# A router's logits from the second attention's query operand, with eight gate columns appended to the output weights

**Trace summary.** How to read it: one execution, slowest core, us unless ns; L and a number is a source line. 1 busy time by engine, 2 the same in 40 slices (tenths; PEclk the granted TensorE clock), 3 DMA queues, 4 the chain that set the end, 5 groups by cost and what they waited for, 6 DMA issues and landing times.

```text
span 516.1 us, 8635 instructions
## 1 busy us (share of the span) xinstructions
PE 481.2 (93%) x3270; PEld 408.4 (79%) x3270; DVE 387.3 (75%) x751; ACT 260.7 (51%) x397; POOL 148.6 (29%) x123
## 2 busy tenths in 40 slices
PE   6999999998999899999998849999999999999991
PEld 4777678896987687777876527988999999999991
DVE  4799999999997869788869785567575675748441
ACT  2667788776854655545645314245434443434120
POOL 4365100010002112022112107224262727264253
PEclk9999999999999999999999969999999999999997
DMA  6423000000000101312211513134454747372031
GB/s 217 144 84 85 8 2 0 1 1 0 2 1 1 42 3 40 123 43 83 70 54 41 180 67 93 32 61 118 136 119 134 151 129 152 103 159 53 1 41 21
DMA packets 37162, 36.06 MB, mean 70 GB/s; under 512 B 6456, under 2 KB 35970, under 8 KB 36994
## 3 DMA queue, kind: packets, MB, share of 16 engines
q1 hardware_dynamic: 30661, 27.65, 17.1%
q0 software_dynamic: 6144, 7.66, 8.9%
q10 hardware_dynamic: 317, 0.21, 0.1%
HBM read 27.70 MB, written 8.39 MB: 70 GB/s over the span
## 4 chain that ended last, share of the span: by engine, by line
PE 61%; DVE 26%; issue 7%; ACT 3%; DMA 2%; POOL 1%; DVEq 0%; ACTq 0%; POOLq 0%
PE PS L1444 13%; PE PS L1445 13%; PE PS L1446 13%; PE PS L1836 5%; PE PS L1778 4%; DVE tmp L1116 4%; DVE hT_lo L1124 4%; DVE tmp L1105 4%; PE PS L1692 4%; PE PS L1467 3%; PE PS L1845 3%; DVE tmp L1093 2%; DVE tmp L1096 2%; DVE xn L985 1%; DVE st L958 1%
## 5 line engine op out<-in xcount | busy, mean ns | idle before, releaser
L1444 PE MATMUL PS<-w_hi,hT_hi 128*128 128x256 f32 x384 | 110.2, 287 | 0.2
L1446 PE MATMUL PS<-w_hi,hT_lo 128*128 128x256 f32 x384 | 108.6, 283 | 0.0
L1445 PE MATMUL PS<-w_lo,hT_hi 128*128 128x256 f32 x384 | 108.6, 283 | 0.0
L929 ACT ACTIVATE tmp<-PS,biasT 128x512 f32<-128x512 f32 (+1 forms) x80 | 43.9, 600 | 111.3 <-PE PS L1446 111.3
L665 POOL DMA_INDIRECT out<-tmp,dst_idx x32 | 56.4, 1762 | 98.6 <-DVE tmp L1400 91.8
L1444 PE MATMUL PS<-xT_hi,w_hi 128*128 128x512 f32 (+1 forms) x224 | 81.1, 362 | 0.4 <-DVE xT_lo L993 0.4
L1445 PE MATMUL PS<-xT_lo,w_hi 128*128 128x512 f32 (+1 forms) x224 | 80.7, 360 | 0.0
L1446 PE MATMUL PS<-xT_hi,w_lo 128*128 128x512 f32 (+1 forms) x224 | 80.4, 359 | 0.0
L1444 PEld LDWEIGHTS PS<-w_hi,hT_hi 128*128 128x128 f32 x384 | 73.5, 191 | 3.4 <-issue 2.3
L1445 PEld LDWEIGHTS PS<-w_lo,hT_hi 128*128 128x128 f32 x384 | 73.5, 191 | 0.9
L1446 PEld LDWEIGHTS PS<-w_hi,hT_lo 128*128 128x128 f32 x384 | 73.5, 191 | 0.0
(11 more groups left out here) (241 smaller groups left out, 873.4 us busy)
## 6 DMA issues: line engine op xcount, KB each, us to landing
w_raw<-in_L_ffn_w SPq DMA_DIRECT2D x72, 256.0 KB, 3.2
residual<-in_x SPq DMA_DIRECT2D x4, 512.0 KB, 5.4
out<-residual SPq DMA_DIRECT2D x3, 512.0 KB, 4.7
normed_rows<-xn SPq DMA_DIRECT2D x3, 512.0 KB, 2.9
kv<-in_L_ffn_b SPq DMA_DIRECT2D x1, 1024.0 KB, 6.4
tmp<-in_L_xattn_Wq SPq DMA_DIRECT2D x2, 256.0 KB, 5.3
out<-residual SPq DMA_DIRECT2D x2, 256.0 KB, 4.1
normed_rows<-xn SPq DMA_DIRECT2D x2, 256.0 KB, 2.3
```

Source lines behind the costliest of these rows:

```text
L929: act.activation(gD[:, G % 2, f, 0:P * n], H[:, G % 2, f, 0:P * n], ACT.Gelu, bias=biasT[:, col:col + 1]).then_inc(e_gelu, 1)
L1444: pe.matmul(o, lh, rh, start=start, stop=False, skip_group_check=skip)
L1445: pe.matmul(o, lh, rl, start=False, stop=False, skip_group_check=skip)
L1446: return pe.matmul(o, ll, rh, start=False, stop=stop, skip_group_check=skip)
```

**Starting point.**

| | before |
|---|---|
| median of 3 runs | 519.07 us (517.28 to 530.43) |
| profiled execution, its own time | 518.06 us |
| its span | 516.1 us |
| TensorE (PE) busy | 481.2 us, 93% |
| VectorE (DVE) busy | 387.3 us, 75% |
| ScalarE (ACT) busy | 260.7 us, 51% |
| GpSimd (POOL) busy | 148.6 us, 29% |
| granted TensorE clock, mean | 0.984 |
| 86 to 118 us (feed-forward): PE, DVE, ACT busy | 31.49, 30.41, 23.98 of 32.00 us |
| 206 to 222 us (second attention): PE, DVE, ACT busy | 15.98, 12.62, 8.88 of 16.00 us |
| 287 to 300 us (behind it): PE, DVE, ACT busy | 9.40, 9.90, 3.20 of 13.00 us |
| 300 to 316 us (dispatch): PE, DVE, ACT busy; clock | 9.99, 12.13, 3.03 of 16.00 us; 0.72 |

**Reference program.**

```python
# LN: layer norm over the 256 columns, no gain and no shift
x = x + tanh(g_xattn[0]) * attention0(LN(x), ctx)
x = x + tanh(g_ffn[0]) * quantised_ffn(LN(x))
x = x + tanh(g_xattn[1]) * (heads(LN(x), ctx) @ Wo + bo)      # 16 heads
xt = LN(x)                                                    # the router's input
logits = xt @ wg                                              # wg: 256 x 8
scores = softmax(logits); gvals, gidx = top_k(scores, 2)
gvals = gvals / gvals.sum(-1)
# position of each choice in its expert by a cumulative count, capacity 512 per expert
disp[e, pos] += xt                                            # rows to their experts
h = gelu(disp @ w1[e] + b1[e]); y = h @ w2[e] + b2[e]
out = sum over the two choices of y * gvals
x = x + tanh(g_ffn[1]) * out
```

**Change tried.** The router's layer norm is linear in the row up to one positive factor per row, `rstd`. With the gate weights centred (each column less its mean), the unscaled logits of x3 = x2 + tanh(g) * (heads @ Wo + bo) are the sum of three parts: LN(x2) @ wg / rstd2, from the operand that the queries already use; heads @ (tanh(g) * Wo @ wg), by eight columns appended to `wo`; and a constant row. The weights and the constant are made on TensorE during the feed-forward, at `g` = 3, 8 and 12, and waited for at `g` = 5, 9 and 13. The choice of two goes by the unscaled logits; `rstd` of stage 3 is multiplied in ahead of the exponential. All turns of the stage 3 rows, with their splits, are gone; the rows are still normed and saved, the last piece by ScalarE (`apply_last`) behind the ranks.

```diff
-APPLY_AT, TURN_AT, COLUMNS_AT = {7: 0, 11: 1, 15: 2}, {8: 0, 12: 1, 16: 2}, {9: 0, 13: 1}
+APPLY_AT, COLUMNS_AT, TOP_AT = {7: 0, 11: 1, 15: 2}, {1: 0, 4: 1, 8: 2, 12: 3}, {7: 0, 11: 1, 13: 2, 16: 3}
...
-        wo = sb("wo", [P, KD, D])
+        wo = sb("wo", [P, KD, D + NE])
...
+        def turns_to(r):
+
+            return sum(1 for q in range(r + 1) if q >= NR or ROUNDS[q][0] != 3)
...
+            def apply_last():
+
+                r = NR - 1
+                first, n = tiles_of(r)
+                act.wait_ge(shift_ready, 3)
+                act.wait_ge(tr_ready, turns_to(r - 2))
+                act.wait_ge(xn_saved[r % 2], 16 * saves_before(r))
+                for i in range(n):
...
+                        act.activation(woT, T[:, 1, :], ACT.Copy).then_inc(woT_copied, 1)
+                    if g == 2 * PAIRS:
+                        act.wait_ge(wp_psum, 1)
+                        act.activation(wo[:, :, D:D + NE], T[:, 0, 0:KD * NE].rearrange("p (k e) -> p k e", k=KD),
+                                       ACT.Copy, scale=tg[:, 1:2]).then_inc(wp_ready, 1)
...
-                if t in (8, 12, 16):
-                    x_hi(round_of(3, TURN_AT[t]))
...
-            copy_logits(2)
-            copy_logits(3)
-            x_hi(round_of(3, 4))
-            copy_logits(4)
-
-            act.wait_ge(rt_in, 1)
-            act.activation(elog, elog, ACT.Exp).then_inc(rt_exp, 1)
+            apply_last()
 
             act.wait_ge(rt_consts, 5)
             act.wait_ge(rt_tile, 1)
             act.activation(sel_tok[:, 0, :, :, :], onehotA, ACT.Copy, scale=part1).then_inc(rt_sel, 1)
+            act.wait_ge(rt_in, 1)
+            act.activation(elog, elog, ACT.Exp).then_inc(rt_exp, 1)
 
             x_hi(NR)
...
+            def centre_gate():
+
+                dve.wait_ge(bo_ready, 1)
+                link(dve.scalar_tensor_tensor(out=wg_raw[:, :, :],
+                                              in0=bcast(T[:, 0, D:D + NE].unsqueeze(1), [P, KD, NE]), scalar=-1.0 / D,
+                                              in1=wg_raw[:, :, :], op0=ALU.mult, op1=ALU.add))
                 link(dve.tensor_copy(wg_hi[:, :, :], wg_raw[:, :, :]))
-                dve.tensor_tensor(wq_lo[:, :, :], wq1_raw, wq_hi[:, :, :].bitcast(F32), ALU.subtract)
                 dve.tensor_tensor(wg_lo[:, :, :], wg_raw[:, :, :], wg_hi[:, :, :].bitcast(F32),
-                                  ALU.subtract).then_inc(late_split, 1)
+                                  ALU.subtract).then_inc(wg_ready, 1)
+                dve.tensor_scalar(bo_unit[:, :], biasT[:, BO1:BO1 + KD], tg[:, 1:2], None, ALU.mult).then_inc(wg_ready, 1)
...
+                if g == PAIRS:
+                    centre_gate()
+                if g == 3 * PAIRS:
+                    dve.wait_ge(wp_psum, 2)
+                    dve.tensor_copy(gate_const[:, :], T[:, 0, 0:NE]).then_inc(wg_ready, 1)
...
+            def heads_logits(s):
+                dve.wait_ge(c_wo, s + 1)
+                dve.tensor_tensor(logits[:, s, :], AT1[:, D:D + NE], logits[:, s, :], ALU.add).then_inc(lg_added, 1)
...
-            def take_logits(c):
+            def rows_logits(c):
+                r = round_of(2, c)
+                here = slice(4 * c, 4 * c + 4)
+                link(dve.reciprocal(spread[:, :], rstd[:, r % NS, :]))
                 dve.wait_ge(lg_ready, c + 1)
-                first, n = PIECES[c]
-                dve.tensor_copy(logits[:, first:first + n, :], logit_rows_bank(c)[:, 0:n, :]).then_inc(lg_copied, 1)
+                dve.tensor_tensor(logits[:, here, :], LG, bcast(spread[:, :].unsqueeze(2), [P, 4, NE]),
+                                  ALU.mult).then_inc(lg_copied, 1)
+                dve.wait_ge(lg_copied, c + 1)
+                link(dve.tensor_tensor(logits[:, here, :], logits[:, here, :], bcast(gate_const[:, :].unsqueeze(1), [P, 4, NE]),
+                                       ALU.add))
...
-                dve.wait_ge(lg_copied, c + 1)
+                dve.wait_ge(lg_added, first + n)
...
-                if t in TURN_AT:
-                    x_lo(round_of(3, TURN_AT[t]))
                 if t == NT:
                     apply(round_of(3, 3))
...
+                    heads_logits(t - 2)
...
-            r3, r4 = round_of(3, 3), round_of(3, 4)
-            x_lo(r3)
+            r4 = round_of(3, 4)
+            heads_logits(NT - 1)
+            top_two(4).then_inc(rt_rank, 1)
             last_stats(r4)
-            apply(r4)
-            take_logits(2)
-            take_logits(3)
-            link(top_two(3))
-            x_lo(r4)
-            link(top_two(2))
-            take_logits(4)
-            top_two(4).then_inc(rt_rank, 1)
-            dve.tensor_tensor(elog, logits, bcast(top[:, :, 0:1], [P, NT, NE]), ALU.subtract).then_inc(rt_in, 1)
+            link(dve.tensor_tensor(elog, logits, bcast(top[:, :, 0:1], [P, NT, NE]), ALU.subtract))
...
+            shifts(r4, 1)
...
+            for d in range(len(PIECES)):
+                r = round_of(3, d)
+                i, n = tiles_of(r)
+                ins = dve.tensor_tensor(elog[:, i:i + n, :], elog[:, i:i + n, :],
+                                        bcast(rstd[:, r % NS, 0:n].unsqueeze(2), [P, n, NE]), ALU.mult)
+            ins.then_inc(rt_in, 1)
...
+                pe.wait_ge(query_loaded, 32)
+                for k in range(KD):
+                    pe.matmul(T[:, 0, D:D + NE], ones_row[:, :], wg_raw[:, k, :], start=(k == 0), stop=(k == KD - 1))
+                for a in range(KD):
+                    for k in range(KD):
+                        ins = pe.transpose(T[:, 1, D * a + P * k:D * a + P * k + P], wo[:, k, P * a:P * a + P], ident[:, :])
                 ins.then_inc(bo_psum, 1)
+
+            def gate_weights():
+
+                T_free()
+                for k in range(KD):
+                    for a in range(KD):
+                        ins = pe.matmul(T[:, 0, NE * k:NE * k + NE], woT[:, D * a + P * k:D * a + P * k + P],
+                                        wg_raw[:, a, :], start=(a == 0), stop=(a == KD - 1))
+                ins.then_inc(wp_psum, 1)
...
+            def gate_constant():
+
+                T_free()
+                pe.wait_ge(wp_ready, 1)
+                for k in range(KD):
+                    pe.matmul(T[:, 0, 0:NE], bcast(bo_unit[:, k:k + 1], [P, P]), wg_raw[:, k, :],
+                              start=(k == 0), stop=False)
+                for k in range(KD):
+                    ins = pe.matmul(T[:, 0, 0:NE], bcast(biasT[:, BV1 + k:BV1 + k + 1], [P, P]), wo[:, k, D:D + NE],
+                                    start=False, stop=(k == KD - 1))
+                ins.then_inc(wp_psum, 1)
...
+                        pe.wait_ge(woT_copied, 1)
+                        pe.wait_ge(wg_ready, 2)
+                    if g == 2 * PAIRS:
+                        gate_weights()
+                    if g == 2 * PAIRS + 1:
+                        pe.wait_ge(wp_ready, 1)
+                    if g == 3 * PAIRS:
+                        gate_constant()
+                    if g == 3 * PAIRS + 1:
+                        pe.wait_ge(wg_ready, 3)
...
-                r = round_of(3, c)
-                pe.wait_ge(xlo_ready, r + 1)
-                if c < 3:
-                    T_free()
-                elif c == 4:
-                    pe.wait_ge(lgT_copied, 4)
-                n = P * PIECES[c][1]
+                r = round_of(2, c)
+                T_free()
                 for k in range(KD):
-                    ins = split_mm(logit_columns_bank(c)[:, 0:n], (wg_hi[:, k, :], wg_lo[:, k, :]), xT(r, k, 0, n),
-                                   k == 0, k == KD - 1)
+                    ins = split_mm(T[0:NE, 0, :], (wg_hi[:, k, :], wg_lo[:, k, :]), xT(r, k), k == 0, k == KD - 1)
...
-                    ins = pe.transpose(AT1[:, P * k:P * k + P], conc[:, s % 2, P * k:P * k + P], ident[:, :])
+                    ins = pe.transpose(AT0[:, D + P * k:D + P * k + P], conc[:, s % 2, P * k:P * k + P], ident[:, :])
...
-                if t in TURN_AT:
-                    transpose_x(round_of(3, TURN_AT[t]))
...
-                        ins = pe.matmul(AT1[:, 256:512], concT[:, s % 2, k, :], wo[:, k, :],
+                        ins = pe.matmul(AT1[:, 0:D + NE], concT[:, s % 2, k, :], wo[:, k, :],
...
-            logits_columns(2)
-            logits_columns(3)
-            logits_rows(2)
-            logits_rows(3)
-            keep_warm(5, 2)
-            transpose_x(round_of(3, 4))
             keep_warm(5, 5)
-            logits_columns(4)
-            logits_rows(4)
-
-
             pe.wait_ge(rt_rank, 1)
```

More of the change, by code:

```diff
@@ L97, in flamingo_gated_two_layers @@
         bo_bc = sb("bo_bc", [P, D])
-        NBR = 4 + 8 + 8 * NE + 6
+        NBR = 4 + 8 + 8 * NE + 8
         biasT = sb("biasT", [P, NBR])
@@ L115, in flamingo_gated_two_layers @@
         shift_by = sb("shift_by", [P, 4, 4])
+        bo_unit = sb("bo_unit", [P, KD])
+        gate_const = sb("gate_const", [P, NE])
```

(106 more changed lines are left out.)

**Effect.** Slower: a run takes 0.87% more time than it did.

The changed kernel takes 522.55 us (median; 521.85 to 533.91), the kernel before 518.28 us in the same runs: a ratio of 1.0087, 95% interval [1.0069, 1.0104]. The change makes it 4.5 us slower by the ratio, and 4.3 us by the medians. The forecast was 518 us. (Some executions of any of these kernels are disturbed, run at a lower clock and take 11 to 13 us more; the ratios leave those out, the medians do not.)

What follows compares the result with a forecast made beforehand. Bounds: TensorE and VectorE's serial chain behind it in the second attention, VectorE in the feed-forward. A gain of 5.5 us, less 1 in the attention and 3.5 in the feed-forward, gave 518 us, between 513.5 and 523.

Steps and rivals of the forecast that it cites:

- The gain behind the attention is 5.5 us.: Behind the attention: the scan of the ranks follows the last output projection by some 4.3 us, not 9.8; 5.5 us gained.
- The guess that the saving of the last rows would land in time: From the scan to the gather: the last rows are saved about 1 us before the indices, so the chain stays.
- the longer idle time of TensorE ahead of the dispatch: Before the dispatch: TensorE's longer idle gap may lengthen the stretch at a clock of 0.72, by up to 1 us.
- The attention loses 1 us.: In the attention: turns go, gate matmuls, turned logits and eight projection columns come in; 1 us lost in sum.
- The sum: Whole kernel: 5.5 us gained behind the attention, less 1 in it, less 3.5 in the feed-forward; a gain of 1 us.
- VectorE gets 1.1 us more in the feed-forward.: In the feed-forward: new small operations on VectorE cost 1.1 us.
- About 2 us of each stall are slack, and 0.8 us lands.: Feed-forward steps 5, 9, 13: TensorE stalls 3 to 4 us each, about 2 us slack; 0.8 us lands each, 2.4 in all.
- The way to the slower side: In the feed-forward: all three stalls pass whole, 3 times 3.5 us instead of 2.4, giving 526 us.

**Why the prediction was wrong.**

The main cause of the measured 4.5 us: three results of the new gate work are read from the one bank pair that TensorE turns its rows into, by small operations at the very end of VectorE's and ScalarE's steps, and TensorE, which needs the bank for its next turns, stands still for them for 4.3, 2.6 and 2.6 us. With the same operations put ahead in the same steps and nothing else changed the kernel took 512.34 us instead of 522.55, 5.8 us faster than the kernel before; with such waits alone added to the kernel before it took 530.49 us instead of 518.18. Between the first step of the feed-forward and the first turn of the heads' output the change took 141.8 us instead of 130.1, and 131.2 us with the operations put ahead: 10.6 us for their place, 1.0 us for all the added work. The gain that the change has elsewhere, 6 to 7 us, is real and smaller than this loss.

1. **"The gain behind the attention is 5.5 us."** Right. From the start of the last output projection to the scan of the ranks it was 10.92 us and is 4.96, so 5.96 us. The guess that the saving of the last rows would land in time held too: from the scan to the experts' first matmul it is 15.2 us in both kernels. The forecast also feared that the longer idle time of TensorE ahead of the dispatch would lengthen the slow clock there. It did not: the idle time grew from 4.9 to 6.8 us, and the stretch at a granted clock of 0.50 lasts 10.2 us in both kernels (298.7 to 308.9 us before, 304.4 to 314.7 after).

2. **"The attention loses 1 us."** Too much: it comes out even. From the first to the last turn of the heads it took 113.1 us and takes 112.5, and the first set of gate matmuls, 0.7 us of loss, stands ahead of that (point 3). The matmuls were priced rightly: the projection went from 1.13 to 1.16 us a tile. The sum left out VectorE's choice of two, which now comes at other tile steps. In the kernel before, the choice for the second chunk stood in step 14, and the chain of waits ran through it:

```profile
273.17 0.43 DVE tmp L1197
...
275.19 0.28 DVE tmp L1213 x4
275.50 0.66 DVE tmp L1216 x5
...
276.87 0.48 DVE nmaxC L1145
```

   These are start, duration and line. From 275.19 to 276.84 us VectorE chose, and the maxima of the last tile (L1145) came only then. The change makes this choice at step 11. From the third turn of the heads from the end to the second, the kernel before takes 7.9 us (277.8 to 285.7) and the changed one 5.8 us (290.4 to 296.2): about 1 us of the difference are TensorE's own turns of the rows, which are gone, and the rest is VectorE. The other tiles together lose 1.5 us, somewhat more than was named. That the moved choice is the cause is read from the chain and wasn't tried alone.

3. **"VectorE gets 1.1 us more in the feed-forward."** The total is near by luck. With the small operations put ahead, step 0 to the first turn of the heads took 131.2 us against 130.1, 1.0 us more. But only 0.3 us of it is VectorE's: from the start of step 0 to that of step 15 it took 99.5 us against 99.1. The other 0.7 us lies behind step 15, where a set of six gate matmuls (1.4 us) and its turned logits (0.34 us) now stand ahead of the first turn of the heads; the forecast had these in the attention.

4. **"About 2 us of each stall are slack, and 0.8 us lands."** This is the step that failed. The three stalls cost 10.6 us and not 2.4. Each step of VectorE begins with a mask on the hidden layer that TensorE made, so the steps can be measured from mask to mask (us; in the third column TensorE's three waits were filled with matmuls of ones, in the fourth the small operations were put ahead in their steps):

| | before | changed | waits filled, clock full | small operations ahead |
|---|---|---|---|---|
| step 5 (first wait) | 6.3 | 10.1 | 8.5 | 6.3 |
| step 6 | 6.3 | 6.5 | 6.5 | 6.3 |
| step 7 | 8.1 | 8.9 | 8.9 | 8.1 |
| step 9 (second wait) | 6.3 | 6.5 | 6.5 | 6.3 |
| step 10 | 6.3 | 6.5 | 6.5 | 6.3 |
| step 11 | 8.1 | 8.9 | 8.9 | 8.1 |
| step 13 (third wait) | 6.3 | 9.8 | 8.4 | 6.3 |
| step 14 | 6.3 | 6.5 | 6.5 | 6.3 |

   The size of the stalls was right: counted from VectorE's mask of the same step, TensorE's turns of the rows begin 3.9, 3.3 and 3.3 us later than before, and 3 to 4 us were named. Three things behind it were wrong.
   - What lands of a stall at full clock, 4.6 us in all three (2.2, 0.3 and 2.1). The forecast's own figures, 3 to 4 us less 2 us of slack, leave 1 to 2 us of each, some 4.5 us for three; its 0.8 us does not follow from them. And the slack was read at step 9 and held for all. From its turns of the rows to VectorE's next mask TensorE needs 8.35 us at full clock, as step 9 of the changed kernel shows, and step 5 of the kernel before had 9.83 us for it:

```profile
72.52 1.06 PE L1464 MATMUL PS<-ident,xn 128*128 128x128 f32 x8 [1.28 <-issue]
82.35 0.69 DVE L1093 TENSOR_SCALAR tmp<-tmp 128x1024 int32<-128x1024 int32 x1
...
107.50 1.10 PE L1493 MATMUL PS<-ident,xn 128*128 128x128 f32 x8 [2.56 <-ACT wo L856]
115.85 0.69 DVE L1110 TENSOR_SCALAR tmp<-tmp 128x1024 int32<-128x1024 int32 x1 [0.38 <-ACT tmp L818]
```

     The first two lines are of the kernel before, the last two of the changed one. The kernel before had 9.8 us at step 5, 11.3 at step 9 (99.68 to 111.00 us) and 9.5 at step 13 (128.34 to 137.85 us): slack of 1.5, 3.0 and 1.2 us. It is largest at step 9 because VectorE makes 1.9 us of row statistics at the end of step 8, so that TensorE runs further ahead there.
   - What follows a stall, 3.0 us, was put at nothing. The stall takes TensorE's lead (its turns at step 5 began 3.6 us ahead of VectorE's mask before, and 0.3 us behind it in the changed kernel), and then TensorE sets the pace: it is busy without a gap from 80 to 101 us, and steps 6, 7, 10, 11 and 14 take 0.3 to 0.8 us longer, at full clock too; another 0.8 us comes behind step 15. A wait that comes while the lead is small costs less idle time: with the second wait alone taken away, the third grew from 2.6 to 4.0 us, and of the 2.6 us of idle time 1.2 us were gained in this stretch.
   - The clock, 3.0 us, was looked for behind the attention and not here. After the first and the third wait TensorE ran for about 3 us at 1.2 GHz, and the turns took 1.94 and 1.97 us instead of 1.07. With all three waits filled by matmuls of ones the clock stayed full, the stretch was 3.0 us shorter and the kernel took 519.62 us, 2.9 us less. The Trainium skill, page "TensorE: Matmul & The Clock Gate", Part 1, says that the throttled state is the default and that activity releases it; by that rule idle time costs matmul time behind it. The trace agrees behind the first and the third stall, with 0.50 in the 3 us that follow, but not behind the second, where the clock stayed at 1.00.

5. **The way to the slower side**, that all three stalls pass whole into the feed-forward, 10.5 us and 526 us in the end. The place of the loss was right, and that its size is near, 10.6 us, is luck: the stalls did not pass whole, only 4.6 us of them did, and the rest is the clock (3.0 us) and the steps behind the stalls (3.0 us), which this way did not have. The end was 522.55 us and not 526 because the stretches behind the first turn of the heads, up to the scan, gave 2.1 us more than the sum had, the setup and the experts 0.4 us each, and because the kernel before takes 518.28 us over ten runs where the sum began from 519.07.

**What to carry to other kernels.**

When two engines pass one buffer to and fro, ask of each new reader where it stands in its own engine's order, not how long it takes: operations of 0.2 us at the end of a step held TensorE for 4.3 us, and further ahead in the same step not at all. In a stage where two engines are both above 90% busy, read the slack at each place where a wait is put, since it differs with what the neighbour does in that step (1.2 to 3.0 us here). Add what the clock may cost behind it (2.9 us for two falls here), and what the following steps cost once the engine has lost its lead (3.0 us here). A wait that is taken away may in part move to the next one (1.4 of 2.6 us here), so take away all of a kind before judging.

**What the runs showed of the hardware.**

The same wait does not always bring the clock down. TensorE's 2.6 us of idle time at step 9 left the clock at 1.00 in the changed kernel, and at 0.50 in the kernel whose first and third waits were filled; the same 2.6 us at step 13 brought it down to 0.50 in the changed kernel, and the kernel before has an idle stretch of 1.98 us at 126 to 128 us with the clock at 1.00. With the second wait taken away, the third was 4.0 us long, and yet the turns behind it ran at full clock (1.09 us); the clock fell to 0.50 only at 139.8 us, 1.2 us after they began. What decides between these, these runs don't settle.

Matmuls of ones into the idle one of two banks kept the clock up and did not delay the turns that follow: at step 5 these begin 31.3 us after step 0, and 31.5 us without the filling. They were put into the bank that no other engine was still reading. The Trainium skill, page "PSUM — Partial Sum Buffer", section "PSUM bank collisions raise a hardware error", says that two engines may not touch one bank in the same 32 partitions at once, even at different bytes. No run here shows it. The turns fill both banks of the pair and the small operations read only the first; whether turning into the second bank first would shorten the wait was not tried.
